# A sixteen-sequence, two-layer transformer kernel: its written instruction order replaced as a whole

## What was changed

Only the string `ORDER` is replaced. It holds the same parts, each once, in another order; every part emits the same instructions, waits and buffers, and the parts of one kind keep the order of their batches. The first 13 lines of the string, the lines where layer 1 begins, and four lines of those where layer 0 ends:

```diff
@@ -4,162 +4,163 @@
 
 
 ORDER = """
-load_cond0 load_x:0 load_cond2 load_cond1 load_g0 load_cond3 ada_c load_qkv load_x:1 load_wa2 cond_mm0 ln1_moments:0 ada0_z
-ln1_rstd:0 vec3 fold_bias ada0_sq ln1_norm:0 ada0_r cond_mm1 cond_sb0 cond_T0 cond_mm2 cond_f0 rows0_copy ada0_q abs_wa1
-cond_sb2 abs_wa0 cond_mm3 load_wa3 fold_T store_rows0 fold_q sum0 load_a0 cond_sb3 xn1T:0 load_a1 fold_k mean0 ada0_T
-round_wa1 fold_mm ada0_qT ln1_moments:1 tern_wa0 fold_m hT:0 abs_wa2 load_rows0:0 tern_wa1 fold_c vec2 ada0_mm abs_a0 q_mm:0
-ada0_y load_a3 v1_mm:0 ada1_z load_rows0:1 qT:0 xb:0 load_mlp ada1_sq v1:0 v0_mm:0 abs_wa3 ada1_r load_x:2 s_mm:0 v0:0 load_a2
-ln1_rstd:1 ada1_q load_a7 load_a4 score_max:0 ada1_T ada1_qT nbias:0 sum1 mean1 ada1_mm round_wa2 exp:0 row_sums:0 probT_mm:0
-probT:0 round_wa3 ln1_norm:1 av_mm:0 x2:0 ada1_gate ln2_moments:0 xn1T:1 cond_T1 hT:1 ada1_y abs_a1 q_mm:1 ln2_rstd:0 cond_f1
-abs_a2 load_a8 xb:1 ln2_norm:0 v1_mm:1 qT:1 xn2T:0 load_a9 v1:1 vec4 tern_wa2 h2T:0 s_mm:1 abs_a3 up0:0 ln1_moments:2 ada2_sq
-tern_wa3 ada2_r v0_mm:1 up1:0 ln1_rstd:2 g0:0 ada2_z load_a6 load_a10 up2:0 load_a5 g1:0 abs_a4 ada2_q up3:0 g2:0 load_a11
-load_rows0:2 score_max:1 load_x:3 ada2_T g3:0 load_g2 ada2_qT ada2_mm abs_a6 down0:0 ada2_y ada3_z abs_a7 abs_a5 ada3_sq
-abs_a9 ada3_r down1:0 abs_a8 abs_a10 ada3_q abs_a11 ada3_T ada3_qT vec5 v0:1 gelu2:0 sum4 nbias:1 ada3_mm gate2:0 mean4 back:0
-round_b1 exp:1 ada3_y vec6 probT_mm:1 probT:1 round_b3 ln1_norm:2 av_mm:1 x3:0 ada4_sq ln1_moments:3 round_b5 row_sums:1 x2:1
-ln2_moments:1 xn1T:2 ada4_r hT:2 ln1_rstd:3 ada4_y abs_wi v1_mm:2 q_mm:2 ln2_rstd:1 ada5_sq ada5_z qT:2 ada5_r vec7 ln2_norm:1
...
-h2T:2 round_wo round_wm2 up0:2 qT:3 tern_wi up1:2 store_rows1 g0:2 xb:3 v0_mm:3 g1:2 tern_wf load_rows1:0 up2:2 abs_wm1
-tern_wg tern_wo v1:3 load_rows v0:3 up3:2 weight_steps ln3_moments:0 mx_a:0 ln3_rstd:0 s_mm:3 g2:2 mx_b:0 g3:2 load_rows0:5
-load_rows2:0 down0:2 score_max:3 load_rows1:1 nbias:3 tern_wm2 exp:3 z_i:0 negated_gn probT_mm:3 z_f:0 ln1_moments:4 down1:2
...
-up2:15 u3:12 am_g:14 sq_u1:12 scales_ifg:14 up3:15 gate_o:13 round_i:14 z_u1:12 g2:15 qT_i:14 g3:15 x5:11 round_f:14 am_u:12
-down0:15 int_i:14 store:11 x4:13 round_g:14 load_rows1:15 u_rstd:12 ln4_moments:13 my_a:13 ln4_rstd:13 qT_f:14 qT_g:14
-down1:15 int_g:14 my_b:13 int_f:14 sq_m:13 quant_u:12 m_rstd:13 gelu2:15 qT_u0:12 z_m:13 qT_u1:12 yi:14 int_u1:12 int_u0:12
-gate2:15 qT_u2:12 yf:14 am_m:13 qT_u3:12 back:15 quant_m:13 si:14 th:14 int_u3:12 yg:14 x3:15 sg:14 fT_mm:14 forget:14
...
+load_cond0 load_x:0 load_cond1 load_cond2 load_g0 load_cond3 ada_c load_qkv ada0_sq ada0_r cond_mm0 ln1_moments:0 ada0_z
+ln1_rstd:0 cond_mm1 cond_sb0 cond_T0 cond_mm2 cond_f0 rows0_copy ada0_q store_rows0 load_x:1 load_wa2 abs_wa1 cond_sb2
+ln1_norm:0 cond_mm3 abs_wa0 fold_bias load_wa3 fold_T load_rows0:0 fold_q sum0 load_mlp fold_k mean0 load_a1 ada0_T round_wa1
+xn1T:0 ada0_qT fold_mm hT:0 ln1_moments:1 tern_wa0 fold_m vec2 tern_wa1 xb:0 fold_c abs_wa2 q_mm:0 vec3 ada0_mm qT:0 v1_mm:0
+ada0_y load_a4 load_a0 ada1_z ada1_sq v0_mm:0 abs_wa3 load_a2 ada1_r v1:0 load_x:2 v0:0 s_mm:0 ln1_rstd:1 load_rows0:1 ada1_q
+load_a3 ada1_T ln1_norm:1 ada1_qT score_max:0 sum1 cond_sb3 nbias:0 mean1 ada1_mm round_wa2 exp:0 row_sums:0 probT_mm:0
+round_wa3 cond_T1 probT:0 av_mm:0 ada1_gate x2:0 abs_a0 ln2_moments:0 xn1T:1 hT:1 cond_f1 ln2_rstd:0 tern_wa2 abs_a1 q_mm:1
+xb:1 ln2_norm:0 load_x:3 tern_wa3 load_rows0:2 xn2T:0 v1_mm:1 h2T:0 abs_a3 up0:0 ada1_y load_a6 vec4 load_a5 up1:0 abs_a2 g0:0
+v1:1 load_a9 ln1_moments:2 g1:0 load_a7 up2:0 load_a10 ada2_z ada2_sq abs_a4 ada2_r up3:0 ln1_rstd:2 ada2_q qT:1 load_a11
+load_a8 abs_a6 v0_mm:1 load_g2 ada2_T ln1_norm:2 s_mm:1 ada2_qT g2:0 ln1_moments:3 g3:0 ada2_mm score_max:1 abs_a7 abs_a5
+down0:0 abs_a9 ada2_y ada3_z ada3_sq vec6 vec5 abs_a10 ada3_r down1:0 ada3_q abs_a11 v0:1 abs_a8 ada3_T gelu2:0 nbias:1
+ada3_qT sum4 ada3_mm mean4 round_b1 exp:1 ada3_y probT_mm:1 probT:1 round_b3 round_b0 av_mm:1 row_sums:1 gate2:0 round_b2
+round_b5 x2:1 back:0 ln2_moments:1 xn1T:2 hT:2 x3:0 ln2_rstd:1 tern_b0 ada4_sq v1_mm:2 q_mm:2 tern_b1 ln2_norm:1 ada4_r
...
+round_wg xb:3 qT:3 ln1_rstd:4 x3:1 store_rows1 load_x:5 tern_wi xn2T:2 round_wo v0_mm:3 h2T:2 round_wm2 tern_wf v1_mm:3
+load_rows1:0 load_rows2:0 up0:2 tern_wg load_rows2:1 up1:2 g0:2 tern_wo weight_steps load_rows v1:3 tern_wm2 up2:2 g1:2
+ln3_moments:0 up3:2 g2:2 load_rows0:4 mx_a:0 ln3_rstd:0 v0:3 s_mm:3 g3:2 mx_b:0 load_rows0:5 load_rows1:1 sq_a:0 ln3_moments:1
+down0:2 score_max:3 nbias:3 exp:3 down1:2 abs_wm1 row_sums:3 z_i:0 z_f:0 am_i:0 probT_mm:3 z_g:0 am_f:0 probT:3 av_mm:3
...
+g1:15 am_i:14 o_rstd:13 sq_a:14 am_o:13 up3:15 sq_u1:12 quant_o:13 a_rstd:14 g2:15 qTo_mm:13 z_u1:12 g3:15 int_o:13 am_f:14
+yo:13 down0:15 am_g:14 gate_o:13 x5:11 am_u:12 load_rows1:15 load_rows2:13 x4:13 u_rstd:12 down1:15 scales_ifg:14
+ln4_moments:13 round_i:14 quant_u:12 round_f:14 ln4_rstd:13 round_g:14 my_a:13 qT_i:14 gelu2:15 qT_f:14 qT_u0:12 int_u0:12
+gate2:15 int_i:14 int_f:14 back:15 my_b:13 qT_g:14 qT_u1:12 int_g:14 qT_u2:12 x3:15 z_m:13 yi:14 sq_m:13 int_u1:12 yf:14
...
```

More of the change, by code:

```diff
@@ L32 @@
[L32 to L50, removed]
@@ L55 @@
[L55 to L59, removed]
@@ L64 @@
-am_i:5 so_rstd:4 sq_u0:3 am_f:5 z_g:5 val2:3 vv:4 gates3:3 up1:6 sq_o:4 z_o:4 am_g:5 silu3:3 u2:3 o_rstd:4 am_o:4 val3:3
-s_mm:7 a_rstd:5 quant_o:4 g0:6 g1:6 u3:3 qTo_mm:4 ln1_rstd:8 up2:6 scales_ifg:5 sq_u1:3 int_o:4 z_u0:3 round_i:5 yo:4 up3:6
-gate_o:4 round_f:5 load_rows1:6 x4:4 g2:6 qT_i:5 g3:6 qT_f:5 v0_mm:7 z_u1:3 ln4_moments:4 round_g:5 down0:6 int_f:5 int_i:5
-v0:7 ln1_norm:8 score_max:7 ln4_rstd:4 nbias:7 my_a:4 u_rstd:3 my_b:4 exp:7 am_u:3 qT_g:5 yi:5 z_m:4 down1:6 int_g:5 quant_u:3
@@ L73 @@
-u2:4 sq_u0:4 o_rstd:5 am_g:6 s_mm:8 am_o:5 a_rstd:6 quant_o:5 g0:7 val3:4 g1:7 ln1_rstd:9 qTo_mm:5 scales_ifg:6 up2:7 u3:4
-round_i:6 int_o:5 z_u0:4 sq_u1:4 yo:5 v0_mm:8 round_f:6 gate_o:5 load_rows1:7 z_u1:4 qT_i:6 round_g:6 qT_f:6 store:3 up3:7
-int_f:6 load_x:10 v0:8 int_i:6 score_max:8 load_rows2:5 g2:7 load_rows0:9 nbias:8 yi:6 x4:5 g3:7 qT_g:6 int_g:6 down0:7 am_u:4
-u_rstd:4 ln1_norm:9 quant_u:4 exp:8 yf:6 probT_mm:8 ln4_moments:5 qT_u0:4 qT_u1:4 down1:7 si:6 my_a:5 ln4_rstd:5 int_u0:4 th:6
@@ L87 @@
-yg:7 int_u2:5 x2:9 fT_mm:7 y_mm:5 ln2_moments:9 sg:7 gate2:8 ln2_rstd:9 qTm_mm:6 fT:7 gate_u:5 back:8 int_m:6 ipT_mm:7 xb:10
-x3:8 xn1T:10 ln2_norm:9 scan:7 gates0:6 val0:6 sgg:7 load_x:12 silu0:6 xn2T:9 load_rows2:7 hT:10 u0:6 gates1:6 load_rows0:11
-x5:5 ob:7 ln3_moments:8 silu1:6 val1:6 sq_so:7 q_mm:10 mx_a:8 ln3_rstd:8 h2T:9 so_rstd:7 mx_b:8 ln1_norm:11 gates2:6 up0:9
-vv:7 z_i:8 silu2:6 u1:6 sq_a:8 z_o:7 sq_o:7 gates3:6 val2:6 silu3:6 z_f:8 up1:9 u2:6 am_i:8 o_rstd:7 am_f:8 val3:6 g0:9 am_o:7
@@ L128 @@
-quant_o:11 g0:13 a_rstd:12 val3:10 g1:13 am_g:12 qTo_mm:11 up2:13 sq_u0:10 ln1_rstd:15 scales_ifg:12 u3:10 round_i:12 z_u0:10
-int_o:11 v1:14 yo:11 v0:14 sq_u1:10 s_mm:14 gate_o:11 round_f:12 load_rows1:13 z_u1:10 qT_i:12 round_g:12 qT_f:12 up3:13
-int_f:12 g2:13 int_i:12 x5:9 am_u:10 g3:13 qT_g:12 yi:12 ln1_norm:15 u_rstd:10 down0:13 x4:11 quant_u:10 si:12 int_g:12 yf:12
-score_max:14 qT_u0:10 th:12 qT_u1:10 down1:13 nbias:14 ln4_moments:11 int_u1:10 ln4_rstd:11 my_a:11 exp:14 my_b:11 int_u0:10
@@ new lines @@
+ada5_qT tern_b3 ada5_b0 load_b10 ada5_b1 exp:2 tern_b4 ada5_b2 vec7 load_b11 probT_mm:2 tern_b5 ada5_b3 probT:2 ada5_b4 abs_wf
+row_sums:2 av_mm:2 round_b7 tern_b6 g3:1 ada5_b5 ln1_norm:3 x2:2 ada5_b6 round_b9 round_b8 tern_b7 down0:1 load_g3 abs_wg
+ln2_moments:2 round_b10 round_b11 ln1_moments:4 down1:1 abs_wo tern_b8 abs_wm2 ln2_rstd:2 tern_b9 ada5_b7 gelu2:1 tern_b10
+ada5_b8 ln2_norm:2 xn1T:3 ada5_b9 gate2:1 hT:3 tern_b11 ada5_b10 sum2 mean2 ada5_b11 round_wi back:1 ada5_y q_mm:3 round_wf
@@ new lines @@
+ln2_moments:3 qT_f:0 int_i:0 int_f:0 ln2_rstd:3 negated_gn qT_g:0 mx_b:1 int_g:0 x3:2 xb:4 yf:0 ln2_norm:3 ln3_moments:2
+round_wm1 xn2T:3 yi:0 h2T:3 up0:3 si:0 th:0 yg:0 up1:3 sg:0 forget:0 z_i:1 fT_mm:0 sgg:0 ipT_mm:0 g0:3 fT:0 up2:3 z_f:1 g1:3
+scan:0 z_g:1 tern_wm1 up3:3 g2:3 ob:0 g3:3 sq_a:1 down0:3 sq_so:0 so_rstd:0 vv:0 am_i:1 sq_o:0 z_o:0 down1:3 am_f:1 ln1_norm:4
+am_g:1 o_rstd:0 am_o:0 load_x:6 output_steps a_rstd:1 quant_o:0 qTo_mm:0 xn1T:4 int_o:0 scales_ifg:1 yo:0 round_i:1 gate_o:0
@@ new lines @@
+round_f:1 load_rows1:2 qT_i:1 x4:0 round_g:1 qT_f:1 ln4_moments:0 int_i:1 int_f:1 gelu2:3 ln4_rstd:0 qT_g:1 my_a:0 int_g:1
+my_b:0 hT:4 yf:1 z_m:0 sq_m:0 yi:1 th:1 q_mm:4 m_rstd:0 am_m:0 ln1_moments:5 gate2:3 ln1_rstd:5 si:1 quant_m:0 yg:1 ln3_rstd:2
+forget:1 qTm_mm:0 sg:1 fT_mm:1 mx_a:2 int_m:0 mx_b:2 gates0:0 val0:0 silu0:0 z_i:2 v1_mm:4 sq_a:2 u0:0 ipT_mm:1 sgg:1 v1:4
+fT:1 gates1:0 scan:1 val1:0 silu1:0 z_f:2 qT:4 gates2:0 u1:0 ob:1 silu2:0 z_g:2 am_i:2 val2:0 sq_so:1 v0_mm:4 am_f:2 sq_u0:0
@@ new lines @@
+u2:0 so_rstd:1 gates3:0 am_g:2 val3:0 silu3:0 a_rstd:2 s_mm:4 v0:4 vv:1 u3:0 sq_o:1 z_o:1 back:3 score_max:4 ln1_norm:5
```

(47 more changed lines are left out.)

172 lines of the change are left out of this document (76 added, 96 removed).

## The computation

```python
# layer 0
cond = jnp.concatenate([t, c], axis=-1) @ Wc + bc
a1, g1, be1, a2, g2, be2 = jnp.split(cond[:, None, :], 6, axis=-1)
h = _layernorm(x, ln1_g, ln1_b) * (1.0 + g1) + be1
Q, K, V = h @ Wq + bq, h @ Wk + bk, h @ Wv + bv
x = x + a1 * (jax.nn.softmax(Q @ K.T / 16) @ V)          # per sequence
h = _layernorm(x, ln2_g, ln2_b) * (1.0 + g2) + be2
x = x + a2 * gelu(gelu(h @ W1 + b1) @ W2 + b2)
# layer 1: its modulation
h = _bitlinear(silu(c), wa0, na0)
h = _hgrn_mlp(h, wa1, na1, wa2, na2)
h = _rmsnorm(_bitlinear(h, wa3, na3, ba3), wr, 1e-06)
s_msa, sc_msa, g_msa, s_mlp, sc_mlp, g_mlp = jnp.split(_bitlinear(h, wa4, na4, ba4), 6, axis=1)
# layer 1: the stream
mx = _layernorm(x) * (1 + sc_msa[:, None, :]) + s_msa[:, None, :]
f = sigmoid(_bitlinear(mx, wf, nf))
i = silu(_bitlinear(mx, wi, ni)) * (1 - f)
o = _rmsnorm(_hgrn_scan(i, f), gn, 1e-05) * silu(_bitlinear(mx, wg, ng))
x = x + g_msa[:, None, :] * _bitlinear(o, wo, no_)
mlp_in = _layernorm(x) * (1 + sc_mlp[:, None, :]) + s_mlp[:, None, :]
x = x + g_mlp[:, None, :] * _hgrn_mlp(mlp_in, wm1, nm1, wm2, nm2)
```

## Where the time went without the edit

| | |
|---|---|
| time, median of 3 runs | 719.8 us (718.1 to 722.78) |
| the profiled execution, its own time | 718.98 us |
| its span in the profile | 717.2 us |
| TensorE busy, matmuls | 611.1 us (85%) |
| VectorE busy | 559.2 us (78%) |
| ScalarE busy | 559.2 us (78%) |
| GpSimd busy | 469.9 us (66%) |
| chain that ended last: TensorE, VectorE, GpSimd, issue, ScalarE, DMA | 40%, 18%, 14%, 13%, 10%, 4% |
| DMA mean rate | 78 GB/s (56.19 MB) |

### Profiler output for the unedited kernel

How to read it: one execution, slowest core, us unless ns; L and a number is a source line. 1 busy time by engine, 2 the same in 40 slices (tenths; PEclk the granted TensorE clock), 3 DMA queues, 4 the chain that set the end, 5 groups by cost and what they waited for, 6 DMA issues and landing times.

```text
span 717.2 us, 12455 instructions
## 1 busy us (share of the span) xinstructions
PE 611.1 (85%) x3479; PEld 462.9 (65%) x3502; DVE 559.2 (78%) x1426; ACT 559.2 (78%) x1208; POOL 469.9 (66%) x691
## 2 busy tenths in 40 slices
...
DMA packets 19972, 56.19 MB, mean 78 GB/s; under 512 B 2304, under 2 KB 4416, under 8 KB 19136
## 3 DMA queue, kind: packets, MB, share of 16 engines
...
...
## 4 chain that ended last, share of the span: by engine, by line
PE 40%; DVE 18%; POOL 14%; issue 13%; ACT 10%; DMA 4%; SPq 1%; DVEq 0%; POOLq 0%; ACTq 0%
PE bank L1659 9%; PE bank L1577 8%; PE bank L1668 6%; PE bank L1557 4%; PE bank L1753 3%; POOL arena L717 2%; POOL arena L750 2%; PE bank L1598 2%; PE bank L1570 2%; DVE ln_st L1047 2%; DVE arena L1108 2%; DVE qu_am L1080 1%; PE bank L1768 1%; PE bank L1549 1%; ACT arena L958 1%
## 5 line engine op out<-in xcount | busy, mean ns | idle before, releaser
L1659 PE MATMUL bank<-arena,w 128*128 128x256 f32 x512 | 122.1, 385 | 0.3 <-ACT arena L897 0.3
L1668 PE MATMUL bank<-arena,w 128*128 128x256 f32 x512 | 117.0, 381 | 1.9 <-ACT arena L897 1.7
L1659 PEld LDWEIGHTS bank<-arena,w 128*128 128x128 f32 x512 | 96.6, 193 | 17.0 <-issue 1.8
L1668 PEld LDWEIGHTS bank<-arena,w 128*128 128x128 f32 x512 | 94.8, 189 | 16.7 <-ACT arena L897 3.6
L750 POOL TENSOR_TENSOR arena<-arena,rows 128x1024 f32<-128x1024 f32 x32 | 75.2, 2355 | 16.0 <-ACT arena L979 15.9
L1557 PE MATMUL bank<-ident,arena 128*128 128x128 f32 x448 | 69.0, 286 | 16.7 <-DVE arena L1150 6.6
L1753 PE MATMUL bank<-tern_wm,arena 128*128 128x512 bf16 x233 | 66.1, 378 | 15.6 <-DVE arena L1268 6.0
L1557 PEld LDWEIGHTS bank<-ident,arena 128*128 128x128 f32 x448 | 52.7, 146 | 32.0 <-issue 10.5
L717 POOL TENSOR_TENSOR arena<-arena,rows 128x512 f32<-128x512 f32 x48 | 60.3, 1273 | 14.7 <-DMA rows<-nm_dram 7.7
L1577 PE MATMUL bank<-arena 128*128 128x256 f32 x256 | 62.7, 388 | 2.1 <-ACT arena L890 1.4
L958 ACT ACTIVATE arena<-arena,round_col,qa_qs 128x256 f32<-128x256 f32 x96 | 50.5, 592 | 15.9 <-DVE qa_qs L1101 15.7
...
## 6 DMA issues: line engine op xcount, KB each, us to landing
...
```

The source lines that it names most:

```text
L1659: last = te.matmul(bank[3 - q % 2][:, m * S:(m + 1) * S], w1[:, k, (2 * q + m) * P:(2 * q + m + 1) * P], h2T[:, k, :], start=k == 0, stop= ...
L1668: last = te.matmul(bank[3][:, c * S:(c + 1) * S], w2[:, k, c * P:(c + 1) * P], g[:, k, :], start=k == 0, stop=k == HC - 1)
```

## Measured

Run time stayed within half a per cent, up by 0.48%.

| | before | after |
|---|---|---|
| time, median of 20 runs each | 718.1 us | 721.7 us |
| lowest to highest | 714.7 to 722.8 us | 715.6 to 724.4 us |
| ratio, 95% interval | | 1.0048 [1.0030, 1.0066] |
| the profiled execution, its own time | 719.0 us | 723.9 us |
| its span | 717.2 us | 722.1 us |

The new order is slower by 0.48%, some 3.5 us, where 713.5 us and "faster" had been forecast. The median of the kernel before lay between 718.1 and 719.8 us in the sessions of this document, so kernels are compared by their ratio to it, timed in the same session.

A forecast was written before the change was run, and what follows sets the result against it. Work stays the same, so only idle time and clock can move, with TensorE's dense stretch nearly full. Two opening gains were subtracted: 719.8 - 4 - 2 = 713.8, say 713.5 us, range 703 to 726.

The forecast's parts named there:

- The opening: Up to 220 us: about 4 us less waiting behind the bias load and 2 us less waiting for rounding on ScalarE.
- The wait behind the bias load: VectorE's third-layer conditioning output waits for bias vector ba3, delaying TensorE's transposes; about 4 of 5.4 us counted as removed.
- the step that used it: VectorE's third-layer output of the conditioning, waiting for ba3, with layer-norm work of the next batches behind it.
- The transposes that were to come earlier: TensorE's transposes at 83.06 us, held up by layer-norm work that stood on VectorE behind the step waiting for ba3.
- the waits of 5.4 and 6.4 us: TensorE's opening waits: 5.4 us of the bias-load kind, 4 counted as won; 6.4 us for ScalarE rounding, 2 counted.
- The dense stretch: 220 to 600 us: TensorE busy 370.0 of 380 us at full clock, so no order can win more than 10 us.
- The stated way to end slower: Dense stretch: one early 0.7 us wait per batch, some 14 batches, 10 us; time near 724 or 730 us.
- The end: After 600 us: x5:11 already written at x3:15 in both orders, remaining chain nearly the same; lag kept, nothing won.
- the favoured direction: Whole kernel: faster by over 1%, chance 0.43, against 0.37 within 1% and 0.20 slower by over 1%.

## Afterwards

### Why the prediction was wrong

The main cause of the outcome: in the new order a tiny VectorE multiply of 0.17 us starts 0.04 us behind a GpSimd multiply over 128x1024 elements at 408 us and is held 2.33 us until that one ends. Behind it on VectorE is written the evacuation for which TensorE waits. TensorE stands still for 2.42 us, and right behind that its granted clock is 1.2 in place of 2.4 GHz for 3.4 us, in which eight matmuls take 3.44 us and not 1.90. From the end of batch 8's last GELU-network matmul to that of batch 11 the new order took 105.7 us, the old one 102.6. Three kernels with the new middle of the string (205 to 492 us) gave 105.5 to 105.7 us, three with the old middle 102.6 to 102.7. Cutting the GpSimd multiplies of one batch into quarters, with the order untouched, cut the hold to 0.69 us, kept the clock up and made that stretch 103.6 us: 2.1 of its 3.1 us are shown to be the hold's, and 1.0 us is not explained. In time the ratio to the kernel before went from 1.0048 to 1.0009 (0.9979 to 1.0038). A second loss of about the same size, 2.9 us, lies in the last 90 us; it is placed but not explained. Against both stands a gain in the opening.

- The opening was to win 6 us. The direction was right and the size too large: with the new opening alone the kernel took 717.7 us, 0.30% less (0.01% to 0.59%), some 2 us. The wait behind the bias load did go: the load was issued at 67.78 instead of 70.75 us and VectorE no longer waits for it. But the step that used it began at 78.25 us, against 78.02 us before, because the matmuls ahead of it were later (75.5 instead of 72.7 us): TensorE waited 3.3 us for a copy that stands behind a weight sum on VectorE, and the granted clock from 60 to 80 us was 0.84, where it had been 1.00. The transposes that were to come earlier came at 84.79 us, against 83.06 before. Shrinking the waits of 5.4 and 6.4 us to 1.6 and 0.4 us was counted as time; other waits took their place (3.6 and 2.9 us).
- The dense stretch, 220 to 600 us, was given no loss in the forecast's sum; the forecast said only that no order can win more than 10 us there, as TensorE is busy 370 of 380 us. That was the step that failed. The argument bounded what an order can win, and left what it can lose out of the sum; in this stretch a single wait of 2.4 us, with the slower matmuls behind it, came out as 3 us. The stated way to end slower had the right place but another shape: a wait of 0.7 us in each of 14 batches, where in fact 2.4 us came once and 220 to 400 us and 425 to 600 us stayed level (174.7 against 174.6 and 170.5 against 170.0 us busy).
- The end was given nothing, because both orders leave the first layer at the same point of the second. That failed too. With the old kernel and only the new end the time rose by 0.47% (0.22% to 0.73%), 3.4 us; but with the new middle in place the old and the new end take the same time, and the old end itself is then 2.0 us longer in its last 90 us. So the new end's order is not all of it. What goes with the loss in the profiles of six kernels (the two orders and four joined from their openings, middles and ends) is the clock: from 650 to 675 us, where TensorE was busy 15.5 of 25 us before, the granted clock is 0.76 and 0.84 of 2.4 GHz in the two kernels that end early, 0.68, 0.66, 0.59 and 0.59 in the four that end late. After 620 us TensorE was at 1.2 GHz for 38 and 36 us in those two, 48 to 51 us in those four. Time and clock also go together with no edit at all: of 68 executions of the kernel before, the 24 with a mean clock of 0.945 or more have a median of 717.5 us, the 8 with 0.935 or less 722.8 us. Whether the clock makes the end late, or only follows from it, no run told apart. In the kernel with only the new end, one more held VectorE instruction (1.49 us at 603.3 us) is followed by a TensorE wait of 1.52 us.
- The sum by the two profiles: -1.2 us up to batch 8, +3.0 us in batch 9, +3.1 us after it, 4.9 us between the spans of 717.2 and 722.1 us. The medians are 3.5 us apart. The range, 703 to 726 us, held the 721.7 us; the point and the favoured direction did not hold. The stretch from 600 us on, priced at nothing, and the dense stretch, priced at nothing, each cost about 3 us, and the opening gave some 2 us instead of 6.

The Trainium skill, in "SBUF — State Buffer", section "Who interferes with whom", says that a VectorE instruction with two SBUF inputs contends with a GpSimd instruction that reads SBUF, and that the one issued second blocks until the first has finished. For GpSimd's wide instructions this case's traces agree: the held instructions are of that kind, and the end of the hold at 408 us (410.43 us) is the end of the GpSimd multiply (410.40 us). For its small ones they do not: those of 0.7 us that raise 128x2 elements to a power held none of the 71 such VectorE instructions that started with over 0.3 us of them to go.
